# The leaky step of a graph attention layer: read from PSUM by VectorE in two operations, with its projection placed behind the second turn on TensorE

## The chip, the cores and the metric

One core of one Trainium2 chip runs the whole kernel. The metric is the device time of one execution in microseconds. TensorE (PE), VectorE (DVE), ScalarE (ACT), GpSimd (POOL) and the DMA queues run side by side, each in the order of its own program, and are held together by semaphores.

## The reference

Two-head graph attention on 4096 nodes of 128 features, then an output projection, a leaky ReLU, a residual and a layer norm:

```python
q = (x @ Wq).reshape(N, HEADS, DH)      # N = 4096, HEADS = 2, DH = DV = 64
k = (x @ Wk).reshape(N, HEADS, DH)
v = (x @ Wv).reshape(N, HEADS, DV)
scores = jnp.einsum('nhd,mhd->hnm', q * SCALE, k)
scores = jnp.where(adj[None, :, :] > 0, scores, NEG_INF)
attn = jax.nn.softmax(scores, axis=-1)
sat = jnp.einsum('hnm,mhd->nhd', attn, v).reshape(N, V_DIM)
out = jnp.concatenate([sat[:SIZE_U] @ weightr, sat[SIZE_U:] @ weightd], axis=0)
out = jax.nn.leaky_relu(out + bias, negative_slope=0.01)
x = _layernorm(x + out, axis=-1)
```

## The kernel before

The 4096 rows are cut into 32 tiles of 128 rows. A *slot* is one head of one tile: `unit = 2 * tile + h`, so each tile has a slot for head 0 and one for head 1. `pair(p)` writes four slots (two tiles); tiles 0 to 3 and tiles 30 and 31 are written out, and tiles 4 to 29 (26 of them) run in a hardware loop. Every engine has its own copy of this order, written out by hand.

All floating point matrices are held as a high and a low half-precision part. In the slot of `unit`:

- PE computes the masked scores for unit + 2, four pieces of 1024 keys (`score`, called by `ahead`, L664; each is 2 x 2 matmuls of 512 columns). It transposes the left half of the exponentials in two blocks of 1024 keys (`turn`, L674: 8 transposes each; the first block of a unit is turned at the end of the slot before, the second in the middle of the unit's slot). It multiplies transposed blocks by v (`attend_turned`, L680/681). The right half of the exponentials comes transposed by DMA (`attend_sent`, L680/681, two parts per slot).
- DVE adds the mask to a piece of scores, takes the row maximum (`mask_max`, L507, called by `take`), makes the low part of a turned block (`lower_turn`, L518), prepares masks (`mask_half`, L494) and does the small steps of the layer norm.
- ACT takes the high part of a turned block (`upper_turn`, L397, `p_hi`) and makes the exponentials of the next unit in two halves (`exps`, L391): part 1 is what POOL splits and the DMA transposes, part 0 is what PE turns.
- POOL splits part 1 into `d_parts` (`upper_send` L302, `lower_send` L307), adds x to the activated tile (`add_x` L320) and issues the loads of the adjacency (`load_adj` L296). SP issues the transposing DMA (`send`, L227).

The epilogue of a tile is spread over later slots. At the end of head 0's slot PE sums and turns the finished tile (`turn_sat` L709); in head 1's slot ACT copies it (`sat_copy` L409), PE projects it (`project_sat`, L717 and L718, four matmuls of 128 columns into the side columns of PSUM bank 7), ACT copies the projection to SBUF (`projection_copy` L414, tile `linear`); in the next head 0's slot DVE computes `active = max(0.01 * linear, linear)` (`leaky` L528), POOL adds x, DVE takes the statistics, and ACT writes the normalised tile in head 1's slot (`normalise` L420, which waits for DVE's `offset` L547).

PSUM holds one turned block at a time (`turned_probs`, two banks). A `turn` thus waits for `lower_turn` of the block before (`lo_ready`), and for the exponentials it reads (`probs_turn`); `upper_turn` waits for the `turn`.

Of the kernel before, what the change touches and what calls it, by code (L numbers as in the profile page):

```python
# [5 lines left out]
ALU = mybir.AluOpType  # L6
ACT = mybir.ActivationFunctionType
AX = mybir.AxisListType
F32 = mybir.dt.float32
# [4 lines left out]
P = 128  # L14
# [5 lines left out]
SLOPE = 0.01  # L20
# [9 lines left out]
def gnn_layer(nc, x, adj, wq, wk, wv, weightr, weightd, bias, out):  # L30
    N, D = x.shape
    TILES = N // P
# [17 lines left out]
    with ExitStack() as ctx:  # L50
        def sb(name, shape, dt):
            return ctx.enter_context(nc.sbuf_tensor(name, shape, dt))

        def sem(name):
            return ctx.enter_context(nc.semaphore(name))
# [31 lines left out]
        sat_cols = sb("sat_cols", [P, P], F32)  # L87
        linear = sb("linear", [P, P], F32)
        active = sb("active", [P, P], F32)
# [63 lines left out]
        sat_projected = sem("sat_projected")  # L153
        linear_ready = sem("linear_ready")
        active_ready = sem("active_ready")
# [224 lines left out]
        def _(act):  # L380
# [29 lines left out]

            def projection_copy(tile):
                act.wait_ge(sat_projected, tile + 1)
                wait(act, active_ready, tile)
                nc.scalar.copy(linear[:, :], ps[:, SAT + 1, SIDE_P:SIDE_P + P]).then_inc(linear_ready, 1)  # L414

            def normalise(tile, pairs_before, par):
# [32 lines left out]
            def pair(p, first, last):  # L449
                for k, h, r, unit, tile, end in slots(p, last):  # L450
# [7 lines left out]
                    if more:  # L458
                        exps(unit + 1, 1 - h, (r + h) % 2, 1)
                    if h == 1 and started:  # L460
                        projection_copy(tile - 1)
                    upper_turn(2 * unit + 1, 2 * k + 1)
# [15 lines left out]
            sat_copy(TILES - 1)  # L478
            projection_copy(TILES - 1)
            normalise(TILES - 2, PAIRS - 1, 0)  # L480
# [3 lines left out]
        def _(dve):  # L484
# [36 lines left out]
            def invert_sums(tile, par):  # L521
                dve.wait_ge(totals_ready, tile + 1)
                nc.vector.reciprocal(inverse[:, par, :], total[:, par, :]).then_inc(inverse_ready, 1)

            def leaky(tile):
                dve.wait_ge(linear_ready, tile + 1)
                wait(dve, resid_ready, tile)
                nc.vector.scalar_tensor_tensor(out=active[:, :], in0=linear[:, :], scalar=SLOPE, in1=linear[:, :],  # L528
                                               op0=ALU.mult, op1=ALU.max).then_inc(active_ready, 1)

# [80 lines left out]
            def pair(p, first, last):  # L611
                for k, h, r, unit, tile, end in slots(p, last):
# [10 lines left out]
                    elif h == 0 and not (first and r == 0) and not (last and r == 1):  # L623
                        mask_half(tile + 1, 1 - r, 1)
                    if h == 0 and not first:
                        leaky(tile - 2)
                    elif h == 1:
                        invert_sums(tile, r)
                    take(1)
                    take(2)  # L630
                    if h == 0 and not first:
                        statistics(tile - 2, r)
                    lower_turn(2 * unit + 1, 2 * k + 1)
                    take(3)
                    if h == 0 and not first:
# [13 lines left out]
            for t in (TILES - 2, TILES - 1):  # L649
                leaky(t)  # L650
                statistics(t, t % 2)
                mean_variance(t, t % 2)
                add_eps(t, t % 2)
                offset_of(t, t % 2)

        @block.tensor
        def _(pe):
# [26 lines left out]
            def attend_turned(n, s, unit, tile, h):  # L684
                i = s % TURNS
                pe.wait_ge(lo_ready, n + 1)
                if i == 0:
                    wait(pe, scaled, unit - 1)
                    if h == 1:
                        wait(pe, linear_ready, tile)  # L690
                for b in range(STEP * BLOCKS):
# [78 lines left out]
            def pair(p, last):  # L770
                first = isinstance(p, int) and p == 0
                for k, h, r, unit, tile, end in slots(p, last):
# [8 lines left out]
                    if begun:  # L781
                        attend_turned(2 * unit - 1, 2 * k - 1, unit - 1, tile - 1 + h, 1 - h)
                    ahead(2)
                    if h == 1 and not (first and r == 0):
                        project_sat(tile - 1)
                    turn(2 * unit + 1, 2 * k + 1, unit, h)
                    if begun:
# [47 lines left out]
```

## Time and profile before

| | |
|---|---|
| time, median of 3 executions | 630.14 us (629.63 to 631.22) |
| time of the profiled execution | 630.46 us |
| its span, first to last instruction | 628.8 us |
| PE, DVE, ACT, POOL busy | 93%, 87%, 76%, 72% of the span |
| granted TensorE clock, mean | 0.992 |

A row of a timeline has the start in us from the span's beginning, the duration in us, the engine, the line, the operation, output and inputs with their shape, the number of instructions merged, and in brackets the idle time just before with the instruction that ended it. PE is pipelined: of two neighbouring matmul rows the distance of the starts tells the time spent, not the printed duration. PEld is PE's weight load, SPq the queue of SyncE.

### The profile page before, as it was taken

Reading aid. Unit: us, or ns where it says so; the run is one execution under the profiler, and the core shown is the slowest. Engines: PE = TensorE matmul, PEld = TensorE weight load, DVE = VectorE, ACT = ScalarE, POOL = GpSimd, SP = SyncE. Lnnn points to the kernel's source line nnn. Section 1 sums busy time; section 2 is a strip of 40 time slices with the busy share of each in tenths; the row PEclk is TensorE's granted clock in tenths of the full one; section 3 lists DMA queues with packets and bytes.
Section 4 is the critical chain, followed back from the end, with each engine's and each line's share of the span. In section 5 each row is a group of like instructions: output and inputs, shape, how many; then the busy total and the mean of one; then the engine's idle time right before and its main releaser. Section 6 shows DMA issues by size and latency. Waiting matters only on the chain.

```text
span 628.8 us, 18297 instructions
## 1 busy us (share of the span) xinstructions
PE 586.7 (93%) x6530; PEld 438.3 (70%) x6530; DVE 548.9 (87%) x990; ACT 476.1 (76%) x631; POOL 453.5 (72%) x294
## 2 busy tenths in 40 slices
PE   6986999999999999999999999999999999999973
PEld 4454776777777777777777777777777777777762
DVE  4798999899999999999999999999999999999942
ACT  4556878787778787787778787877787887877771
POOL 1025877888778877787778777887778777887771
PEclk9998999999999999999999999999999999999997
DMA  8999999999999999999999999999999999999662
GB/s 184 210 213 204 185 181 187 175 177 180 189 175 176 185 187 178 172 183 186 181 175 183 181 188 175 175 179 190 176 175 183 185 183 173 183 179 186 119 126 60
DMA packets 285249, 111.39 MB, mean 177 GB/s; under 512 B 266800, under 2 KB 275760, under 8 KB 284720
## 3 DMA queue, kind: packets, MB, share of 16 engines
q1 hardware_dynamic: 276448, 77.61, 65.0%
q0 software_dynamic: 8784, 33.56, 33.9%
q8 instruction: 10, 0.16, 0.1%
q14 instruction: 7, 0.06, 0.0%
HBM read 69.73 MB, written 2.10 MB: 114 GB/s over the span
## 4 chain that ended last, share of the span: by engine, by line
PE 49%; issue 14%; ACT 12%; DVE 11%; DMA 7%; POOL 4%; DVEq 1%; POOLq 0%; SPq 0%; ACTq 0%
PE ps L664 18%; PE ps L674 14%; ACT rows L391 7%; PE ps L680 7%; DVE rows L507 5%; DMA dt_parts<-d_parts 5%; ACT p_hi L397 5%; PE ps L681 4%; DVE mask L494 3%; PE ps L709 3%; POOL resid L320 2%; DMA mask<-in_adj_dram 1%; POOL d_parts L307 1%; PE ps L755 1%; DMA x_rows<-in_x_dram 1%
## 5 line engine op out<-in xcount | busy, mean ns | idle before, releaser
L507 DVE CUSTOM_DVE_ANT_0 rows<-ps,mask 128x1024 f32<-128x1024 f32 x256 | 307.2, 1218 | 37.2 <-PE ps L674 27.8
L391 ACT ACTIVATE rows<-rows,shift,exp_scale 128x2048 f32<-128x2048 f32 x128 | 268.5, 2098 | 0.0
L307 POOL TENSOR_TENSOR d_parts<-rows,d_parts 128x2048 f16<-128x2048 f32 x64 | 262.3, 4098 | 1.8
L397 ACT CAST p_hi<-ps 128x1024 f16<-128x1024 f32 x128 | 129.0, 1008 | 58.9 <-PE ps L674 55.6
L518 DVE TENSOR_TENSOR p_lo<-ps,p_hi 128x1024 f16<-128x1024 f32 x128 | 155.9, 1218 | 16.0 <-ACT p_hi L397 15.7
L664 PE MATMUL ps<-k_split,q_hi 128*128 128x512 f16 x512 | 153.2, 381 | 11.4 <-DVE maxes L507 11.3
L302 POOL CAST d_parts<-rows 128x2048 f16<-128x2048 f32 x64 | 121.2, 1893 | 56.7 <-ACT rows L391 47.5
L664 PE MATMUL ps<-k_split,q_lo 128*128 128x512 f16 x512 | 152.7, 380 | 0.0
L674 PE MATMUL ps<-ident,rows 128*128 128x128 f32 x1024 | 136.9, 277 | 12.8 <-ACT rows L391 11.3
L674 PEld LDWEIGHTS ps<-ident,rows 128*128 128x128 f32 x1024 | 114.5, 141 | 47.2 <-issue 23.0
L680 PE MATMUL ps<-v_split,dt_parts 128*128 128x128 f16 x1024 | 103.8, 220 | 2.4 <-DMA dt_parts<-d_parts 2.4
L680 PE MATMUL ps<-v_split,p_hi 128*128 128x128 f16 x1024 | 104.1, 220 | 0.3 <-DVE p_lo L518 0.3
L681 PE MATMUL ps<-v_split,p_lo 128*128 128x64 f16 x1024 | 100.7, 193 | 0.0
L681 PE MATMUL ps<-v_split,dt_parts 128*128 128x64 f16 x1024 | 100.5, 193 | 0.0
L680 PEld LDWEIGHTS ps<-v_split,dt_parts 128*128 128x128 f16 x1024 | 90.2, 98 | 10.2 <-DMA dt_parts<-d_parts 2.8
L680 PEld LDWEIGHTS ps<-v_split,p_hi 128*128 128x128 f16 x1024 | 90.3, 98 | 7.7 <-DVE p_lo L518 0.5
L681 PEld LDWEIGHTS ps<-v_split,p_lo 128*128 128x128 f16 x1024 | 88.6, 98 | 7.9
L681 PEld LDWEIGHTS ps<-v_split,dt_parts 128*128 128x128 f16 x1024 | 88.6, 98 | 7.9
L664 PEld LDWEIGHTS ps<-k_split,q_lo 128*128 (+1 forms) x512 | 50.2, 98 | 60.9 <-issue 0.6
L320 POOL TENSOR_TENSOR resid<-active,x_rows 128x128 f32<-128x128 f32 x32 | 14.6, 456 | 79.5 <-DVE active L528 74.8
L384 ACT ACTIVATE shift<-top,neg_scale 128x1 f32<-128x1 f32 x64 | 18.6, 291 | 41.8 <-DVE top L514 41.8
L664 PEld LDWEIGHTS ps<-k_split,q_hi 128*128 (+1 forms) x512 | 34.8, 98 | 18.8 <-DVE maxes L507 17.1
(65 smaller groups left out, 441.1 us busy)
## 6 DMA issues: line engine op xcount, KB each, us to landing
x_cols<-in_adj_dram POOLq DMA_DIRECT2D x58, 512.0 KB, 6.7
mask<-in_adj_dram POOLq DMA_DIRECT2D x3, 1024.0 KB, 8.9
x_rows<-in_x_dram SPq DMA_DIRECT2D x4, 512.0 KB, 5.7
out_dram<-normed SPq DMA_DIRECT2D x32, 64.0 KB, 5.7
q_hi<-dt_parts SPq DMA_DIRECT2D x4, 256.0 KB, 11.7
q_lo<-dt_parts SPq DMA_DIRECT2D x4, 256.0 KB, 13.7
dt_parts<-d_parts SPq DMA_TRANSPOSE x64, 8.5
q_hi<-dt_parts SPq DMA_DIRECT2D x4, 192.0 KB, 5.2
```

The source lines that it names most:

```text
L302: nc.gpsimd.tensor_copy(d_parts[:, h, 0, :], rows[:, h, SEND_COLS]).then_inc(send_hi_ready, 1)
L307: nc.gpsimd.tensor_tensor(d_parts[:, h, 1, :], rows[:, h, SEND_COLS], d_parts[:, h, 0, :], ALU.subtract)\
L320: nc.gpsimd.tensor_tensor(resid[:, par, :], active[:, :], x_flat[:, bass.ds(t * P, P)], ALU.add)\
L391: nc.scalar.activation(rows[:, h, c], rows[:, h, c], ACT.Exp, bias=shift[:, h:h + 1], scale=exp_scale[:, :], accum_out=sums[:, par, h, par ...
L397: nc.scalar.copy(p_hi[:, s % 4, :], turned_probs).then_inc(hi_ready, 1)
L494: nc.vector.tensor_scalar(mask[:, par, c], src, 0.0, MASKED, ALU.is_le, ALU.mult).then_inc(masked, 1)
L507: nc.vector.tensor_tensor_reduce(out=rows[:, h, c], in0=wide_scores(par), in1=mask[:, tile_par, c], scale=1.0, scalar=2 * MASKED, op0=ALU. ...
L518: nc.vector.tensor_tensor(p_lo[:, s % 4, :], turned_probs, p_hi[:, s % 4, :], ALU.subtract)\
L664: last = nc.tensor.matmul(wide_scores(par)[:, i * CHUNK:(i + 1) * CHUNK], q[:, h, tile_cols], k_split[:, h, c], start=q is q_hi, stop=q is ...
L674: last = nc.tensor.transpose(turned_probs[:, b * P:(b + 1) * P], rows[:, h, c], ident[:, :])
L680: nc.tensor.matmul(ps[:, SAT + h, 0:2 * DH], hi, v, start=start, stop=False, skip_group_check=True)
L681: return nc.tensor.matmul(ps[:, SAT + h, 0:DH], lo, v[:, 0:DH], start=False, stop=stop, skip_group_check=True)
```

## The change

The leaky step no longer goes through ACT. In head 1's slot DVE multiplies the projection in PSUM by 0.01 into a new tile `sloped` (`slope`), and behind the next `lower_turn` takes the maximum of the projection in PSUM and `sloped` (`leaky`). ACT's `projection_copy` and DVE's operation in head 0's slot are gone. On PE `project_sat` stands behind the slot's `turn` instead of ahead of it, and PE's first use of bank 7 for the next tile waits for `active_ready` in place of `linear_ready`.

```diff
-            def projection_copy(tile):
-                act.wait_ge(sat_projected, tile + 1)
-                wait(act, active_ready, tile)
-                nc.scalar.copy(linear[:, :], ps[:, SAT + 1, SIDE_P:SIDE_P + P]).then_inc(linear_ready, 1)
...
                     if more:
                         exps(unit + 1, 1 - h, (r + h) % 2, 1)
-                    if h == 1 and started:
-                        projection_copy(tile - 1)
                     upper_turn(2 * unit + 1, 2 * k + 1)
...
+            def slope(tile):
+                dve.wait_ge(sat_projected, tile + 1)
+                nc.vector.tensor_scalar(sloped[:, :], ps[:, SAT + 1, SIDE_P:SIDE_P + P], SLOPE, None, ALU.mult)\
+                  .then_inc(sloped_ready, 1)
+
             def leaky(tile):
-                dve.wait_ge(linear_ready, tile + 1)
+                dve.wait_ge(sloped_ready, tile + 1)
                 wait(dve, resid_ready, tile)
-                nc.vector.scalar_tensor_tensor(out=active[:, :], in0=linear[:, :], scalar=SLOPE, in1=linear[:, :],
-                                               op0=ALU.mult, op1=ALU.max).then_inc(active_ready, 1)
+                nc.vector.tensor_tensor(active[:, :], ps[:, SAT + 1, SIDE_P:SIDE_P + P], sloped[:, :], ALU.max)\
+                  .then_inc(active_ready, 1)
...
-                    if h == 0 and not first:
-                        leaky(tile - 2)
-                    elif h == 1:
+                    if h == 1:
                         invert_sums(tile, r)
                     take(1)
                     take(2)
                     if h == 0 and not first:
                         statistics(tile - 2, r)
+                    elif h == 1 and not (first and r == 0):
+                        slope(tile - 1)
                     lower_turn(2 * unit + 1, 2 * k + 1)
+                    if h == 1 and not (first and r == 0):
+                        leaky(tile - 1)
                     take(3)
...
                     if h == 1:
-                        wait(pe, linear_ready, tile)
+                        wait(pe, active_ready, tile)
...
                     ahead(2)
+                    turn(2 * unit + 1, 2 * k + 1, unit, h)
                     if h == 1 and not (first and r == 0):
                         project_sat(tile - 1)
-                    turn(2 * unit + 1, 2 * k + 1, unit, h)
                     if begun:
                         attend_sent(unit - 1, 1 - h, tile - 1 + h, 0)
```

PE's instructions in the loop, in the middle of head 1's slot: the last matmuls of `ahead(2)`, then the projection, then the 8 transposes of the turn. The line numbers of the changed kernel are one higher here. Before:

```order
461 L664 MATMUL ps<-k_split,q_lo 128x512 x2
462 L717 ISA [waits sat_ready]
463 L717 MATMUL ps<-w_out,sat_cols 128x128
464 L718 MATMUL ps<-bias_rows,ident 128x128
465 L171 REGISTER_ALU [waits probs_turn]
466 L674 MATMUL ps<-ident,rows 128x128 [waits lo_ready]
467 L674 MATMUL ps<-ident,rows 128x128 x7
468 L699 REGISTER_ALU
```

And now:

```order
461 L665 MATMUL ps<-k_split,q_lo 128x512 x2
462 L171 REGISTER_ALU [waits probs_turn]
463 L675 MATMUL ps<-ident,rows 128x128 [waits lo_ready]
464 L675 MATMUL ps<-ident,rows 128x128 x7
465 L718 ISA [waits sat_ready]
466 L718 MATMUL ps<-w_out,sat_cols 128x128
467 L719 MATMUL ps<-bias_rows,ident 128x128
468 L700 REGISTER_ALU
```

The turn and the projection have changed places; nothing else of PE's order has moved.

DVE's instructions in the loop, the second half of head 1's slot, from `take(2)` to `offset_of`. Before:

```order
200 L507 ISA rows,maxes<-ps,mask 128x1024 [waits scored]
201 L507 ISA maxes 128x1
202 L517 REGISTER_ALU
203 L518 TENSOR_TENSOR p_lo<-ps,p_hi 128x1024 [waits hi_ready]
204 L177 REGISTER_ALU [waits turned]
205 L507 ISA rows,maxes<-ps,mask 128x1024 [waits scored]
206 L507 ISA maxes 128x1
207 L547 TENSOR_SCALAR offset<-moments,rstd 128x1 [waits rstd_ready]
```

And now:

```order
202 L499 ISA rows,maxes<-ps,mask 128x1024 [waits scored]
203 L499 ISA maxes 128x1
204 L519 TENSOR_SCALAR sloped<-ps 128x128 [waits sat_projected]
205 L509 REGISTER_ALU
206 L510 TENSOR_TENSOR p_lo<-ps,p_hi 128x1024 [waits hi_ready]
207 L525 TENSOR_TENSOR active<-ps,sloped 128x128 [waits resid_ready,sloped_ready]
208 L177 REGISTER_ALU [waits turned]
209 L499 ISA rows,maxes<-ps,mask 128x1024 [waits scored]
210 L499 ISA maxes 128x1
211 L544 TENSOR_SCALAR offset<-moments,rstd 128x1 [waits rstd_ready]
```

Two operations of 128 columns have come in, one on each side of `lower_turn`. In head 0's slot the operation L528 between `mask_half` and `take(1)` is gone.

## Rows read from the trace of the kernel before

**Rows 1.** One tile's stretch: length, PE busy (x), granted clock, DMA share, GB/s.

```profile
300.00:318.00 18.00, 17.49 (x202) 1.00 1.03 182
```

**Rows 2.** Who waited for whom: us in total, times, longest.

```profile
PE ps L674 <- ACT rows L391: 11.3, 32, 1.8
```

**Rows 3.** Timeline of PE over one tile and the next head 0's slot.

```profile
302.02 1.04 PE L674 MATMUL ps<-ident,rows 128*128 128x128 f32 x8
...
306.47 1.09 PE L674 MATMUL ps<-ident,rows 128*128 128x128 f32 x8
...
311.01 0.38 PE L717 MATMUL ps<-w_out,sat_cols 128*128 x2
...
311.46 1.04 PE L674 MATMUL ps<-ident,rows 128*128 128x128 f32 x8
...
314.55 0.60 PE L664 MATMUL ps<-k_split,q_hi 128*128 128x512 f16 x2
314.99 0.59 PE L664 MATMUL ps<-k_split,q_lo 128*128 128x512 f16 x2
315.83 1.09 PE L674 MATMUL ps<-ident,rows 128*128 128x128 f32 x8 [0.25 <-ACT rows L391]
...
319.84 1.04 PE L674 MATMUL ps<-ident,rows 128*128 128x128 f32 x8
...
324.22 1.09 PE L674 MATMUL ps<-ident,rows 128*128 128x128 f32 x8
```

**Rows 4.** Timeline of ACT in the same tile.

```profile
306.07 0.19 ACT L391 ACTIVATION_READ_ACCUMULATOR rows<-rows,shift,exp_scale 128x1 f32 x1
...
307.89 0.29 ACT L384 ACTIVATE shift<-top,neg_scale 128x1 f32<-128x1 f32 x1 [1.37 <-DVE top L514]
308.09 0.99 ACT L397 CAST p_hi<-ps 128x1024 f16<-128x1024 f32 x1
...
312.60 1.01 ACT L397 CAST p_hi<-ps 128x1024 f16<-128x1024 f32 x1 [0.68 <-PE ps L674]
...
315.51 0.19 ACT L391 ACTIVATION_READ_ACCUMULATOR rows<-rows,shift,exp_scale 128x1 f32 x1
...
316.26 0.49 ACT L420 ACTIVATE normed<-resid,offset,rstd 128x128 f32<-128x128 f32 x1 [0.30 <-DVE offset L547]
316.66 0.28 ACT L384 ACTIVATE shift<-top,neg_scale 128x1 f32<-128x1 f32 x1
```

**Rows 5.** Timeline of DVE in the same tile.

```profile
302.26 0.28 DVE L528 SCALAR_TENSOR_TENSOR active<-linear 128x128 f32<-128x128 f32 x1
302.71 1.23 DVE L507 CUSTOM_DVE_ANT_0 rows<-ps,mask 128x1024 f32<-128x1024 f32 x1 [0.16 <-issue]
...
305.21 1.21 DVE L518 TENSOR_TENSOR p_lo<-ps,p_hi 128x1024 f16<-128x1024 f32 x1
...
312.27 1.22 DVE L507 CUSTOM_DVE_ANT_0 rows<-ps,mask 128x1024 f32<-128x1024 f32 x1
...
313.65 1.23 DVE L518 TENSOR_TENSOR p_lo<-ps,p_hi 128x1024 f16<-128x1024 f32 x1 [0.15 <-ACT p_hi L397]
...
315.93 0.21 DVE L547 TENSOR_SCALAR offset<-moments,rstd 128x1 f32<-128x1 f32 x1
...
317.21 1.23 DVE L507 CUSTOM_DVE_ANT_0 rows<-ps,mask 128x1024 f32<-128x1024 f32 x1 [0.89 <-PE ps L674]
```

**Rows 6.** Groups of instructions by line: count, busy us, mean ns of one.

```profile
L597 DVE SCALAR_TENSOR_TENSOR p_lo<-ps,factors,p_hi 128x1024 f16<-128x1024 f32 x4 | 5.1, 1283 | 0.9 <-ACT p_hi L439 0.9
...
L597 DVE SCALAR_TENSOR_TENSOR q_lo<-ps,factors,q_hi 128x512 f16<-128x512 f32 x2 | 1.5, 750 | 0.8 <-ACT q_hi L435 0.8
```

**Rows 7.** The chain that ended last, near the start: start, us, what.

```profile
95.74 12.04 DMA dt_parts<-d_parts
```

**Rows 8.** Timeline of SP's queue: the transposing DMA's issue.

```profile
309.78 13.42 SPq L227 DMA_TRANSPOSE dt_parts<-d_parts  x2
```

**Rows 9.** The page's DMA issues: median us from issue to landing at the end.

```profile
dt_parts<-d_parts SPq DMA_TRANSPOSE x64, 8.5
```

More of the change, by code:

```diff
@@ L87, in gnn_layer @@
         sat_cols = sb("sat_cols", [P, P], F32)
-        linear = sb("linear", [P, P], F32)
+        sloped = sb("sloped", [P, P], F32)
         active = sb("active", [P, P], F32)
@@ L153, in gnn_layer @@
         sat_projected = sem("sat_projected")
-        linear_ready = sem("linear_ready")
+        sloped_ready = sem("sloped_ready")
         active_ready = sem("active_ready")
@@ L478, in _ @@
             sat_copy(TILES - 1)
-            projection_copy(TILES - 1)
             normalise(TILES - 2, PAIRS - 1, 0)
@@ L649, in _ @@
             for t in (TILES - 2, TILES - 1):
-                leaky(t)
+                if t == TILES - 1:
+                    slope(t)
+                    leaky(t)
                 statistics(t, t % 2)
```

## The prediction

> **What bounds the kernel now.** I read the page's shares first (table above): PE is busy 93% of the span, more than any other engine. In the steady part it is 17.49 of 18.00 us, at the full granted clock (1.00, its 2.4 GHz level) [rows 1]. So time can come only out of what PE loses. The view of waits names a loss that comes once per tile: a turn waits for ACT's exponentials, 32 times, 11.3 us in all [rows 2]. The timeline of PE shows where and how large it is. A tile has four turns; in the rows they start at 302.02 and 306.47 (head 0's slot), 311.46 and 315.83 (head 1's), and the next tile begins at 319.84 [rows 3]. The distances are 4.45, 4.99, 4.37 and 4.01, together 17.82 us; in the next tile the first is 4.38 (319.84 to 324.22), and that tile takes 17.75. Mean 17.785.
>
> The reader should see what fills each distance. Ahead of 315.83 the last score's second half starts at 314.99; the half before it took 0.44 (314.55 to 314.99), so PE is free at 315.42 and the turn starts 0.41 later. It waits for a chain: the turn at 311.46 must end before ACT's p_hi can start at 312.60, then come the exponentials, whose last instruction (315.51, 0.19 long) ends at 315.70 [rows 4], and 0.13 later PE goes on. That chain, turn to turn, is 4.37 us, and it starts when the middle turn starts. Just ahead of that turn stands the projection, from 311.01 to 311.46: 0.45 us of PE.
>
> **The projection behind the turn.** The turn of head 1's slot starts 0.45 earlier, and with it the ACT chain of 4.37. PE's own work from turn to turn was 315.42 - 311.46 = 3.96, and with the projection it is 4.41, just longer than the chain. So the distance 4.99 becomes 4.54 and the 4.37 becomes 4.41: 0.41 less per tile. PE's work is only reordered; the projection fills the hole.
>
> **The leaky step out of head 0's slot.** DVE's operation starts at 302.26 and the next take at 302.71 [rows 5], so up to 0.45 comes out of DVE there; I count 0.36, since a register step of 0.16 may stay in part. What does it give? In the first tile of the rows the second turn of head 0 (306.47) follows DVE's lower part (305.21 + 1.21 = 306.42) at 0.05, while ACT's exponentials end at 306.07 + 0.19 = 306.26 and would allow 306.39. So 0.08 comes back there. In the other tile of a pair the distance is 4.38 already, which is ACT's chain: nothing. Mean 0.04 per tile. The rest of those 0.36 us is slack for DVE, needed below.
>
> **The two new operations.** No row shows a 128-column DVE operation out of PSUM. Upper bound by the nearest PSUM rows: 1283 ns at 1024 columns and 750 at 512 [rows 6] give 1.04 ns per column and 217 ns beside it, so 350 ns for 128 columns. Lower bound: the SBUF form of the same width lasts 0.28 [rows 5]. Neighbouring instructions overlap: the take at 302.71 lasts 1.23, but DVE's rows of that size follow each other at 1.14 to 1.15, so about 0.08 less counts in the stream. One operation thus takes 0.20 to 0.27; I take 0.21, nearest to the row of this width, and 0.42 for both. Below 0.20 nothing in the rows points. The Trainium skill, "VectorE: DVE Perf Modes", errata section, says a VectorE instruction pays 58 cycles beside its elements from SBUF but 120 from PSUM; as an estimate by that page each operation would take 0.26 us and both 0.52, a rule that speaks against reading the projection twice from PSUM. The sum below goes by the rows.
>
> Where do these 0.42 lie? I set the first turn at 302.02 as before. The second is at 306.39, the third at 310.93, the fourth at 315.34. DVE runs without a pause from take(1) of head 0 on, so it is 0.36 earlier: the take at 312.27 starts at 311.91, and the slope at 313.06 (1.15 on). The projection then ended before 312.6 (turn from 310.93, 0.87 long, then 0.45 and some 0.2 for the last matmul to come out), so the slope doesn't wait; margin 0.5. It covers the 0.15 that lower_turn idles now for p_hi [rows 5]: lower_turn starts at 313.27, the new leaky at 314.41, take(3) at 314.62, the offset at 315.76 (before: 315.93). Behind the offset ACT's normalise is queued, behind that the shift and the next p_hi: 0.33 later, 0.40 later [rows 4], and 0.20 later (307.89 to 308.09), so p_hi starts at 316.69. The turn that it reads ends soon enough (315.34 + 1.20 = 316.54). DVE's lower_turn wants to follow take(0), which starts 1.38 behind PE's turn (315.83 to 317.21), at 316.72, so lower_turn at 317.87, for which p_hi must start by about 316.82. Slack 0.13, and 0.05 more until PE's next turn would be held up. So at 0.42 for both the DVE work costs nothing; the cover is used up at about 0.6, and from there each 0.1 us costs 0.1 us per tile. PE's new wait for active_ready (the attend at the slot's end, some 316.3) sees the leaky step end at 314.7: no cost, and behind it queue only PE's own matmuls.
>
> ACT's copy (0.27) was in ACT's idle time ahead of p_hi at 312.60 (0.68 idle behind it) [rows 4]: its removal is worth nothing. POOL's add_x no longer waits for DVE, so the splitting in head 0's slot and its DMA move up by about half a microsecond. The sent blocks are not late now: issued at 309.78 [rows 8], needed when PE is through the turn of 319.84, at 320.7, which is 10.9 us.
>
> **The sum.** The new tile is 4.37 + 4.54 + 4.41 + 4.01 = 17.33 against 17.785: 0.455 us less, in the loop's 26 tiles 11.8 us. Tiles 3 and 30, written out, have the same holes; I give them 0.4 each, 0.8 us. For tiles 0 to 2 I count nothing, since a DMA of 12.04 us [rows 7] sets the pace there; at the end ACT's copy and DVE's one operation become two DVE operations, nothing either. Sum 12.6 us: the profiled execution's 630.46 becomes 617.9 (its span 628.8 becomes 616.2). That execution is 0.3 above the median of the runs, 630.14; against the median the time is 617.5. I say 617.6.
>
> **The rivals.**
>
> *DVE takes back part.* If each new operation brings an idle stretch of 0.16 to 0.2 for its registers and waits, as the one at 302.71 has [rows 5], both cost 0.79 instead of 0.42, 0.19 above the cover of 0.6. Then p_hi of head 0's slot is late, then lower_turn, then PE's turn: 0.19 x 26 = 4.9 us back, 622.5. Against it: the new instructions carry their waits themselves, and one has 1.2 us of lower_turn ahead of it. The 0.52 worked out from the Trainium skill's page "VectorE: DVE Perf Modes" would stay inside the cover.
>
> *The DMA queues already set the pace.* Their share is 1.03 over a tile [rows 1]. If they were full, 17.785 us per tile would stay and PE would wait for dt_parts instead of for ACT: 630. Against it: PE has 2.4 us between the landing and the use at the usual 8.5 us [rows 9], and the stretch shows 182 GB/s in 18 us, where the new pace asks for 187.
>
> *Slower: POOL's earlier work makes the transposes collide with the adjacency loads.* POOL now issues the load and the split parts earlier, and a transposing DMA under such load took 12.04 us at the start [rows 7]. The limit is 10.9 us from issue to use. If one of a tile's two took 12.04, PE would wait 1.1 us per tile, more than the 0.455 won: +0.69 x 26 = 17.9, 648. It decides from 11.4 us of landing time on. Against it: the loads stay one per slot, as now.
>
> **The numbers.** Forecast 0.70; DVE takes back part 0.12; DMA sets the pace 0.10; slower 0.06; 0.02 for a larger gain than PE's order allows by these rows. The forecast's own range is 615.5 to 620.5 (the 0.36 taken as 0.45 or 0.25, tiles 1 and 2 giving 0.4 each, or 0.1 us per tile less). The range for 8 in 10 takes in the DVE rival up to 0.85 for both operations: 615.2 to 624.5. About 0.3% (1.9 us) is what a measurement can tell from no change. Faster 0.80, within it 0.12, slower 0.08: the forecast and the DVE case lie beyond it, less 0.02 for stronger forms of the DVE case, which go to the other two.
>
> **What would show it.** Right: per tile 17.3 us between projections; the wait of the turn for ACT's exponentials nearly gone in head 1's slot, still there in head 0's; POOL's wait for DVE's active gone; slope with no idle time before it. Wrong: a wait of DVE's lower_turn for ACT's p_hi in head 0's slot (DVE rival); PE waiting for dt_parts (DMA); slope waiting for PE's projection, which would mean that I have placed DVE too late.

## The result and the profile after

The changed kernel takes 625.49 us (median, 624.38 to 629.5) against 630.62 us (629.63 to 633.15) of the kernel before on the same chip. The ratio is 0.9916, 95% interval 0.99 to 0.9932. That is 5.1 us less, where the prediction had 12.6 less and nothing above 624.5 in its range. The profiled execution takes 624.86 us, 5.6 less than the one of before, with a span of 623.0 us and a mean granted clock of 0.994 (before 0.992), so the clock is the same to 0.002.

In all rows of after, line numbers are those of the changed kernel: turn L675, projection L718 and L719, `take` L499, `lower_turn` L510, `mask_half` L486, slope L519, leaky L525, offset L544, `top_of` (the small reduction that closes a slot's maxima) L506. The same 18 us window as in [rows 1], with the busy time of PE, PEld, DVE, ACT and POOL in this order:

```profile
300.00:318.00 18.00, 17.58 (x212) 13.40 (x210) 17.02 (x32) 13.89 (x19) 14.20 (x10) 1.00 1.03 181
```

DVE is busy 17.02 of 18.00 us (16.51 in the same window before). PE's idle time has shrunk, and DVE is left with hardly any. PE's timeline over one tile and a half (start, duration):

```profile
312.81 1.05 PE L675 MATMUL ps<-ident,rows 128*128 128x128 f32 x8
316.79 1.04 PE L675 MATMUL ps<-ident,rows 128*128 128x128 f32 x8
321.29 1.09 PE L675 MATMUL ps<-ident,rows 128*128 128x128 f32 x8
325.83 1.04 PE L675 MATMUL ps<-ident,rows 128*128 128x128 f32 x8
326.70 0.39 PE L718 MATMUL ps<-w_out,sat_cols 128*128 x2
330.24 1.05 PE L675 MATMUL ps<-ident,rows 128*128 128x128 f32 x8
334.47 1.09 PE L675 MATMUL ps<-ident,rows 128*128 128x128 f32 x8
```

The two distances in head 1's slot are as forecast: 321.29 to 325.83 is 4.54, and 325.83 to 330.24 is 4.41 (in [rows 3] 4.99 and 4.37). The miss is in head 0's slot. Forecast were 4.01 and 4.37, together 8.38. In the tile of the first rows they are 3.98 and 4.50, together 8.48. In the next tile the first is 4.23 (330.24 to 334.47) and the second 4.67 (to 339.14), together 8.90. The tiles alternate so through the whole loop, 17.43 us and 17.85 us, against a forecast of 17.33. The excess is 0.10 in one and 0.52 in the other; 13 pairs of tiles make 8.1 us of it. The forecast gain of 12.6 less 8.1 is 4.5, near the 5.1 measured.

The waits (who waited for whom: us in total, times, longest), the turn's wait first, which answers to [rows 2]:

```profile
PE ps L675 <- ACT rows L391: 3.7, 5, 1.8
DVE sloped L519 <- PE ps L719: 5.4, 2, 3.8
POOL resid L320 <- DVE active L525: 8.9, 2, 4.8
DVE rows L499 <- DVE mask L486: 8.3, 26, 0.4
PEld ps L675 <- DVE p_lo L510: 21.4, 53, 0.7
```

PE's wait for the exponentials is down from 11.3 us to 3.7, the slope waits for the projection only twice in the program, and POOL waits for `active` twice instead of once per tile (8.9 us, before 74.8). What is new stands in the last two rows. Once per tile of the loop a `take` is shown waiting for the mask that DVE itself has just made, and PE's weight loads for the turn wait for DVE's `lower_turn` 53 times, 21.4 us (before 27 times, 10.6 us). In head 0's slot DVE sets the pace. The DMA does not: its landing time, the answer to [rows 9], is almost unchanged.

```profile
dt_parts<-d_parts SPq DMA_TRANSPOSE x64, 8.6
```

DVE's timeline around the slots' border shows where the time goes. First the border that has no loop jump in it, between 312 and 322 us:

```profile
313.73 0.16 DVE L506 TENSOR_REDUCE top<-maxes 128x1 f32<-128x4 f32 x1
314.21 1.22 DVE L499 CUSTOM_DVE_ANT_0 rows<-ps,mask 128x1024 f32<-128x1024 f32 x1 [0.32 <-PE ps L675]
...
315.43 1.23 DVE L510 TENSOR_TENSOR p_lo<-ps,p_hi 128x1024 f16<-128x1024 f32 x1
316.57 0.68 DVE L486 TENSOR_SCALAR mask<-x_cols 128x2048 bf16<-128x2048 bf16 x1
317.53 1.23 DVE L499 CUSTOM_DVE_ANT_0 rows<-ps,mask 128x1024 f32<-128x1024 f32 x1 [0.27 <-DVE mask L486]
```

Then the second half of the next head 1's slot, with the two new operations, and the border behind it, which is where DVE's loop jumps back:

```profile
328.23 0.28 DVE L519 TENSOR_SCALAR sloped<-ps 128x128 f32<-128x128 f32 x1
328.43 1.21 DVE L510 TENSOR_TENSOR p_lo<-ps,p_hi 128x1024 f16<-128x1024 f32 x1
329.56 0.28 DVE L525 TENSOR_TENSOR active<-ps,sloped 128x128 f32<-128x128 f32 x1
329.76 1.21 DVE L499 CUSTOM_DVE_ANT_0 rows<-ps,mask 128x1024 f32<-128x1024 f32 x1
...
331.13 0.16 DVE L506 TENSOR_REDUCE top<-maxes 128x1 f32<-128x4 f32 x1
332.05 1.22 DVE L499 CUSTOM_DVE_ANT_0 rows<-ps,mask 128x1024 f32<-128x1024 f32 x1 [0.76 <-PE ps L675]
...
334.33 0.68 DVE L486 TENSOR_SCALAR mask<-x_cols 128x2048 bf16<-128x2048 bf16 x1
335.38 1.22 DVE L499 CUSTOM_DVE_ANT_0 rows<-ps,mask 128x1024 f32<-128x1024 f32 x1 [0.36 <-DVE mask L486]
```

And the same places in the kernel before, where 299.38 is the first `take` behind the jump and 317.21 [rows 5] the one at the border without it:

```profile
298.34 0.16 DVE L514 TENSOR_REDUCE top<-maxes 128x1 f32<-128x4 f32 x1
299.38 1.23 DVE L507 CUSTOM_DVE_ANT_0 rows<-ps,mask 128x1024 f32<-128x1024 f32 x1 [0.88 <-PE ps L674]
...
301.67 0.68 DVE L494 TENSOR_SCALAR mask<-x_cols 128x2048 bf16<-128x2048 bf16 x1
...
316.16 0.16 DVE L514 TENSOR_REDUCE top<-maxes 128x1 f32<-128x4 f32 x1
...
319.49 0.69 DVE L494 TENSOR_SCALAR mask<-x_cols 128x2048 bf16<-128x2048 bf16 x1
320.09 0.29 DVE L528 SCALAR_TENSOR_TENSOR active<-linear 128x128 f32<-128x128 f32 x1
320.46 1.22 DVE L507 CUSTOM_DVE_ANT_0 rows<-ps,mask 128x1024 f32<-128x1024 f32 x1
```

Four things are to be seen. **The price was right:** from the start of either new operation to the next row is 0.20 (328.23 to 328.43, 329.56 to 329.76). **The freed time is not there:** in the tile without the jump, mask_half ends at 317.25 and the next `take` starts at 317.53, 0.28 later, with nothing between them. Before, the leaky step stood in that place, and the distance was 0.28 as well (320.18 to 320.46). In the tile behind the jump it is 0.37 (335.01 to 335.38), and before it was 0.36 (302.35 to 302.71 [rows 5]). From the start of head 0's first `take` to the start of its second turn nothing is gained therefore: behind the jump 7.09 before (299.38 to 306.47 [rows 3]) and 7.09 after (332.05 to 339.14); in the other tile 7.01 before (317.21 to 324.22) and 7.08 after (314.21 to 321.29).

**ACT's chain is a little late in the tile without the jump:** these last 0.07 us stand ahead of `lower_turn`, which starts 1.22 behind the `take` (314.21 to 315.43) and not 1.15 as before (317.21 to 318.36). It starts when ACT's p_hi has ended, and ahead of p_hi stands ACT's `normalise` (L415), which waited for DVE's `offset`:

```profile
313.82 0.49 ACT L415 ACTIVATE normed<-resid,offset,rstd 128x128 f32<-128x128 f32 x1 [0.92 <-DVE offset L544]
...
314.41 0.99 ACT L397 CAST p_hi<-ps 128x1024 f16<-128x1024 f32 x1
```

**The jump shows:** at the border without it the `take` starts 1.40 behind PE's turn (312.81 to 314.21; before 1.38, 315.83 to 317.21). At the other it starts 1.81 behind (330.24 to 332.05), 0.92 after the start of `top_of`. The profile puts the 0.76 us of idle time there down to PE, but the turn is 1.05 long and had ended at 331.29, as had `top_of`; whatever DVE does in those 0.76 us, PE was done. Before, the jump could not be told from the rows: from `top_of` to the `take` it was 1.04 with it (298.34 to 299.38) and 1.05 without it (316.16 to 317.21).

### The profile page after: what moved, and what is told of

The parts are those of the page before. It is cut to its first block, busy times and chain, and to the rows that moved or that the text cites. A ratio compares the mean times of both kernels' runs of the same rounds, so it can differ in the third digit from the quotient of the medians.

```text
span 623.0 us, 18266 instructions
## 1 busy us (share of the span) xinstructions
PE 582.8 (94%) x6530; PEld 434.2 (70%) x6530; DVE 554.7 (89%) x1022; ACT 463.9 (74%) x599; POOL 453.5 (73%) x294
## 4 chain that ended last, share of the span: by engine, by line
PE 47%; DVE 18%; issue 16%; DMA 9%; ACT 4%; POOL 3%; DVEq 2%; SPq 1%; POOLq 0%; ACTq 0%
PE ps L665 19%; PE ps L675 9%; DVE rows L499 9%; PE ps L681 8%; DMA dt_parts<-d_parts 4%; PE ps L682 4%; DVE p_lo L510 3%; DVE mask L486 3%; POOL d_parts L307 3%; DMA q_lo<-dt_parts 2%; PE ps L710 2%; ACT rows L391 2%; DMA mask<-in_adj_dram 1%; DMA x_rows<-in_x_dram 1%; DVE active L525 1%
## 5 line engine op out<-in xcount | busy, mean ns | idle before, releaser
L499 DVE CUSTOM_DVE_ANT_0 rows<-ps,mask 128x1024 f32<-128x1024 f32 x256 | 307.1, 1218 | 32.7 <-PE ps L675 17.6
L307 POOL TENSOR_TENSOR d_parts<-rows,d_parts 128x2048 f16<-128x2048 f32 x64 | 262.2, 4097 | 1.8
L510 DVE TENSOR_TENSOR p_lo<-ps,p_hi 128x1024 f16<-128x1024 f32 x128 | 155.7, 1217 | 8.0 <-ACT p_hi L397 7.9
L675 PEld LDWEIGHTS ps<-ident,rows 128*128 128x128 f32 x1024 | 113.7, 141 | 45.2 <-DVE p_lo L510 21.4
L675 PE MATMUL ps<-ident,rows 128*128 128x128 f32 x1024 | 136.6, 277 | 6.7 <-ACT rows L391 3.7
L486 DVE TENSOR_SCALAR mask<-x_cols 128x2048 bf16<-128x2048 bf16 x58 | 39.9, 688 | 0.0
```

The source lines that it names most:

```text
L307: nc.gpsimd.tensor_tensor(d_parts[:, h, 1, :], rows[:, h, SEND_COLS], d_parts[:, h, 0, :], ALU.subtract)\
L486: nc.vector.tensor_scalar(mask[:, par, c], src, 0.0, MASKED, ALU.is_le, ALU.mult).then_inc(masked, 1)
L499: nc.vector.tensor_tensor_reduce(out=rows[:, h, c], in0=wide_scores(par), in1=mask[:, tile_par, c], scale=1.0, scalar=2 * MASKED, op0=ALU. ...
L510: nc.vector.tensor_tensor(p_lo[:, s % 4, :], turned_probs, p_hi[:, s % 4, :], ALU.subtract)\
L675: last = nc.tensor.transpose(turned_probs[:, b * P:(b + 1) * P], rows[:, h, c], ident[:, :])
```

## The experiments

All times are against the kernel before on the same chip (630.6 to 630.9 us), and "tiles" are the distances of the projections in the loop.

**The hole behind the mask.** My theory was that the leaky step had been free where it stood, since the `take` behind `mask_half` waits for the mask in any case. The rival was that the 0.36 us had been freed and that the new operations cost more than 0.20 each. Two kernels add an operation whose result nobody reads, of the same form, over 128 columns, to the changed kernel's head 0's slot: one behind the mask, where the leaky step stood, the other ahead of it.

```diff
                         mask_half(tile + 1, 1 - r, 1)
+                        nc.vector.scalar_tensor_tensor(out=filler[:, :], in0=ident[:, :], scalar=SLOPE, in1=ident[:, :],
+                                                       op0=ALU.mult, op1=ALU.max)
```

> The changed kernel with one more DVE operation of 128 columns (0.21 us in the stream, its result unused) between mask_half and take(1) in head 0's slot, where the old leaky step stood. Theory: take(1) waits there for the mask just made, 0.28 to 0.36 us, so the operation costs nothing, 625.5 us (within 0.8). Rival, DVE is simply full: 0.21 us per tile, 26 to 28 tiles, 631 us.

Measured: 628.0 us (625.49 to 631.62), ratio 0.9962 (0.9947 to 0.9977). In the profile the turn distances are those of the changed kernel (4.23 and 4.67, 3.97 and 4.50), so in the steady tiles the filler costs nothing. The median of the time missed the expectation by 2.5 us. One tile of the profile is 19.29 us long instead of 17.85, and there the filler lasted 1.98:

```profile
545.29 0.68 DVE L487 TENSOR_SCALAR mask<-x_cols 128x2048 bf16<-128x2048 bf16 x1
545.89 1.98 DVE L623 SCALAR_TENSOR_TENSOR filler<-ident 128x128 f32<-128x128 f32 x1
547.79 1.21 DVE L500 CUSTOM_DVE_ANT_0 rows<-ps,mask 128x1024 f32<-128x1024 f32 x1
```

POOL's timeline at the same time:

```profile
545.82 1.90 POOL L303 CAST d_parts<-rows 128x2048 f16<-128x2048 f32 x1 [1.42 <-ACT rows L392]
```

The filler ends (547.87) just behind POOL's operation (547.72). So the hole took the filler as expected, and a second effect, which the experiments further down come back to, can cost time beside it. The profiled execution, of 625.49 us, is the fastest of the twelve; that the slower ones hold the filler more often is not shown, but the third filler below speaks for it.

> The changed kernel with the same extra DVE operation, now ahead of mask_half in head 0's slot. Theory: outside the hole DVE sets the pace in head 0's slot of every tile, so it costs 0.21 us per tile, 631 us. Rival, PE and ACT still set the pace and DVE has slack, as I had predicted: 625.5 us.

Measured: 630.39 us, ratio 1.0002 (0.9982 to 1.0022), tiles 18.05 and 17.63, thus 0.20 each more than the changed kernel. The same operation costs 0.20 us per tile ahead of the mask and, where POOL does not hold it up, nothing behind it.

Since the filler of the first kernel had been held beside POOL, a third one used an operation with one input, a `bn_stats` over 128 columns, in the same place behind the mask.

> The changed kernel with an extra bn_stats of 128 columns (one input in SBUF, result unused) behind mask_half in head 0's slot, in place of the two-input filler. Theory: it fits into the wait for the mask, and unlike an operation with two inputs in SBUF it isn't held up by a POOL operation that has just started: 625.5 us, 0.992 of before. Rival, the filler's own time cost the 2.5 us between the filler kernel's median and the changed kernel's: 628 us again.

Measured: 625.5 us (623.62 to 629.16), ratio 0.9928 (0.9902 to 0.9954), tiles 17.85 and 17.43: the changed kernel's own. The hole takes a short operation free of charge.

**Closing the hole.** The mask could also be made elsewhere, at the end of head 1's slot behind `top_of`.

```diff
-                    elif h == 0 and not (first and r == 0) and not (last and r == 1):
-                        mask_half(tile + 1, 1 - r, 1)
...
+                    if h == 1 and not last:
+                        mask_half(tile + 2, r, 1)
```

> The changed kernel with mask_half of part 1 moved from head 0's slot to the end of head 1's slot before, behind top_of. Theory: this takes the mask's 0.6 us and the wait of 0.3 behind it out of the path from take(0) to the second turn in head 0's slot, and lets DVE's jump back of the loop run under the mask; a pair takes about 35.0 instead of 35.28 us, 622 us (range 620 to 623.5). Rival, DVE is full by the sum of its work wherever it stands: 625.5 us.

Measured: 662.56 us, ratio 1.0503 (1.049 to 1.0517). This was a plain miss. DVE's and POOL's timelines, in this order:

```profile
313.34 2.48 DVE L486 TENSOR_SCALAR mask<-x_cols 128x2048 bf16<-128x2048 bf16 x1
```

```profile
311.14 4.09 POOL L307 TENSOR_TENSOR d_parts<-rows,d_parts 128x2048 f16<-128x2048 f32 x1
```

The mask takes 2.48 us in place of 0.68: it starts beside POOL's long operation and ends (315.82) 0.59 after that one does (315.23). The hole itself did close: in head 0's slot the `take` starts 1.14 after `lower_turn` (316.88 to 318.02), as close as two such operations follow each other elsewhere. The new place of the mask, not the closed hole, decides this kernel's time.

**Each half of the change by itself.** First PE's new order alone: the kernel before, with the projection behind the turn and ACT's copy later in the slot to fit, behind the exponentials of part 0; DVE as before.

```diff
                     if more:
                         exps(unit + 1, 1 - h, (r + h) % 2, 1)
-                    if h == 1 and started:
-                        projection_copy(tile - 1)
                     upper_turn(2 * unit + 1, 2 * k + 1)
                     if more:
                         exps(unit + 1, 1 - h, (r + h) % 2, 0)
+                    if h == 1 and started:
+                        projection_copy(tile - 1)
...
+                    turn(2 * unit + 1, 2 * k + 1, unit, h)
                     if h == 1 and not (first and r == 0):
                         project_sat(tile - 1)
-                    turn(2 * unit + 1, 2 * k + 1, unit, h)
```

> The kernel before with only PE's order changed (projection behind the turn); ACT's copy is kept, behind the exponentials of part 0 so that it is not ahead of p_hi, and DVE's one leaky operation stays in head 0's slot. Theory: DVE then has 0.4 us less in head 1's slot and its leaky step lies in the wait for the mask; a pair takes about 35.1 us, 623.5 us (range 622 to 625). Rival, the gain of the change came from taking ACT's copy away: 630 us.

Measured: 618.53 us (617.49 to 619.52), ratio 0.9806 (0.9792 to 0.9821). It is the fastest of all kernels here, 7.0 us below the changed one, and 5 us below what was expected of it. PE's turns and projections:

```profile
306.40 1.04 PE L674 MATMUL ps<-ident,rows 128*128 128x128 f32 x8
307.28 0.39 PE L717 MATMUL ps<-w_out,sat_cols 128*128 x2
310.81 1.05 PE L674 MATMUL ps<-ident,rows 128*128 128x128 f32 x8
314.79 1.04 PE L674 MATMUL ps<-ident,rows 128*128 128x128 f32 x8
319.16 1.09 PE L674 MATMUL ps<-ident,rows 128*128 128x128 f32 x8
323.70 1.04 PE L674 MATMUL ps<-ident,rows 128*128 128x128 f32 x8
324.58 0.39 PE L717 MATMUL ps<-w_out,sat_cols 128*128 x2
```

The distances are 4.41, 3.98, 4.37 and 4.54: 17.30 from projection to projection, and 17.45 in the tile behind the jump. DVE's timeline in head 0's slot has the leaky step where the hole is:

```profile
314.44 0.68 DVE L494 TENSOR_SCALAR mask<-x_cols 128x2048 bf16<-128x2048 bf16 x1
315.04 0.28 DVE L528 SCALAR_TENSOR_TENSOR active<-linear 128x128 f32<-128x128 f32 x1
315.40 1.22 DVE L507 CUSTOM_DVE_ANT_0 rows<-ps,mask 128x1024 f32<-128x1024 f32 x1
```

From the mask's end (315.12) to the `take` is 0.28, with an operation in it; in the changed kernel it was 0.28 (317.25 to 317.53) with none. The expectation gave back too little: about 0.2 us per pair of tiles against the changed kernel's 35.28, where the pair here is 0.53 shorter (34.75). The series further down shows why.

The other half: DVE's two operations and no ACT copy, PE's order as before (the edit is shown against the changed kernel, as are those that follow).

```diff
-                    turn(2 * unit + 1, 2 * k + 1, unit, h)
                     if h == 1 and not (first and r == 0):
                         project_sat(tile - 1)
+                    turn(2 * unit + 1, 2 * k + 1, unit, h)
```

> The change without its part on PE: the two DVE operations in head 1's slot, no copy on ACT, but the projection again ahead of the turn. Theory: the gain comes from PE's order alone; before, DVE idles 0.89 us ahead of head 0's first take, so two operations of 0.2 fit: 630.5 us (629.5 to 632). Rival, part of the gain came from ACT's or POOL's relief: 627 us.

Measured: 630.72 us, ratio 1.001 (0.9996 to 1.0025), tiles 17.74 and 17.89. The DVE part alone, with ACT's copy gone, gains nothing. PE's order alone gains 12 us with ACT's copy still there, nearly all that was forecast without it, so the copy was worth next to nothing. With both parts, 7 of the 12 are gone.

**The loop jump.** The changed kernel again, with DVE's loop taking two pairs of tiles per round, so half of the jumps go.

```diff
-            with dve.Fori(2, PAIRS - 1) as p:
-                pair(p, False, False)
+            pair(2, False, False)
+            with dve.Fori(0, (PAIRS - 4) // 2) as q:
+                pair(2 * q + 3, False, False)
+                pair(2 * q + 4, False, False)
```

> The changed kernel with DVE's loop written as two pairs per round (pair 2 ahead of it), so that its jump back comes 6 times instead of 13. Theory: behind the jump the first take starts 0.76 us after the last operation, 0.40 later than PE's turn would allow; 7 jumps less give 2.8 us, 622.7 us (621.5 to 624). Rival, the 0.76 is a wait for the turn, as the profile names it, or DVE is full by its work: 625.5 us.

Measured: 623.81 us (623.22 to 625.0), ratio 0.9899 (0.988 to 0.9917). The tiles run 17.95, 17.43, 17.46, 17.43: only the one behind a jump that is left is long. DVE's jump is the cause of the long tiles. The gain is 1.7 us against the changed kernel where 2.8 were expected: a jump that goes gives back 0.39 (17.85 to 17.46), but one over the longer body costs 0.10 more (17.95), which makes 7 x 0.39 - 6 x 0.10 = 2.1 us.

**Less DVE work in head 1's slot.** PE's new order, and one DVE copy of the projection in head 1's slot, with the leaky step from that copy back behind the mask:

```diff
-                nc.vector.tensor_scalar(sloped[:, :], ps[:, SAT + 1, SIDE_P:SIDE_P + P], SLOPE, None, ALU.mult)\
-                  .then_inc(sloped_ready, 1)
+                wait(dve, active_ready, tile)
+                nc.vector.tensor_copy(linear[:, :], ps[:, SAT + 1, SIDE_P:SIDE_P + P]).then_inc(linear_ready, 1)
...
-                nc.vector.tensor_tensor(active[:, :], ps[:, SAT + 1, SIDE_P:SIDE_P + P], sloped[:, :], ALU.max)\
-                  .then_inc(active_ready, 1)
+                nc.vector.scalar_tensor_tensor(out=active[:, :], in0=linear[:, :], scalar=SLOPE, in1=linear[:, :],
+                                               op0=ALU.mult, op1=ALU.max).then_inc(active_ready, 1)
...
-                    if h == 1:
+                    if h == 0 and not first:
+                        leaky(tile - 2)
+                    elif h == 1:
...
-                    if h == 1 and not (first and r == 0):
-                        leaky(tile - 1)
```

> The changed kernel with a different split of the leaky step: in head 1's slot DVE only copies the projection to SBUF (one operation), and one operation on the copy in head 0's slot, right behind mask_half, makes the leaky step. Theory: the second one lies in the wait for the mask and costs nothing, so DVE's path is 0.21 us shorter in head 1's slot: at most 0.28 per tile and pair side less, 3 to 4 us, 622 us (621 to 623.5). Rival, DVE's work counts wherever it stands: 625.5 us.

Measured: 621.71 us (621.12 to 622.49), ratio 0.9863 (0.9843 to 0.9883), tiles 17.65 and 17.30. With the others of PE's new order this makes a series:

| DVE operations in head 1's slot for the projection | tile behind the jump | the other tile | time |
|---|---|---|---|
| none (PE's order alone) | 17.45 | 17.30 | 618.53 |
| one (copy on DVE) | 17.65 | 17.30 | 621.71 |
| two (the change) | 17.85 | 17.43 | 625.49 |

Behind the jump each operation costs its 0.20 in full, while in the other tile the first is free and only the second costs 0.13. These 0.13 can be read off: the first `take` starts 1.40 behind PE's turn and not 1.34 as with none, which is 0.06, and `lower_turn` waits its 0.07 for p_hi.

**The fast order and two pairs per round.** Would the kernel of PE's order alone gain from fewer jumps?

> The kernel with only PE's order changed (copy on ACT behind the exponentials, one leaky operation on DVE in head 0's slot) and DVE's loop of two pairs per round. Theory: of its two tiles the one behind the jump takes 17.45 us, the other 17.30; 7 jumps less give 1.0 us: 617.5 us. Rival, the longer tile has another cause than the jump: 618.5 us, the same as without it.

Measured: 619.12 us (618.06 to 619.62), ratio 0.9809 (0.979 to 0.9828), no better than 618.53. Four tiles run 17.30, 17.39, 17.30 and 17.55 to 17.59. The jump that goes saves 0.06, and the one that stays costs at least 0.10 more, as a jump over the longer body did in the kernel with two pairs too (17.95 instead of 17.85). So of the 0.15 by which the tile behind the jump is longer in this order, the jump makes only 0.06; the other 0.09 is as large as the difference between the two gaps behind the mask (0.37 and 0.28), but no run shows that as its cause.

**Which operations POOL holds up.** Two kernels, timed once each, with one operation more than the changed kernel behind `top_of`, at the end of head 1's slot, where the mask had been held: one input (`bn_stats`), or two (`tensor_tensor`).

```diff
+                    if h == 1 and not last:
+                        nc.vector.bn_stats(filler[:, :], ident[:, :])
```

> The changed kernel with an extra bn_stats (one input in SBUF, 128 columns, result unused) behind top_of in head 1's slot, where POOL is in its 4.1 us operation. Theory: only operations that read SBUF through both inputs, or the mask's fast form, are held by POOL; this one lasts 0.29 us. Behind the top it delays the jump back and the first take by up to 0.21 each: 628 us. Rival, the mask lasted 2.48 us there because anything at that place is held: 1.5 to 2.5 us for this one too.

Measured: 625.58 us, tiles 17.88 and 17.42. DVE's rows:

```profile
330.98 0.16 DVE L507 TENSOR_REDUCE top<-maxes 128x1 f32<-128x4 f32 x1
331.05 0.28 DVE L642 BATCH_NORM_STATS2 filler<-ident 128x6 f32<-128x128 f32 x1
331.92 1.23 DVE L500 CUSTOM_DVE_ANT_0 rows<-ps,mask 128x1024 f32<-128x1024 f32 x1 [0.59 <-issue]
```

It lasts 0.28, though POOL's operation runs from 328.78 for 4.10 us: it is not held. Nor did it cost the time that I had expected. From `top_of` to the `take` is 0.94 here and 0.92 without it, so the filler lies under the jump. So the 0.76 us are no fixed pause behind the last operation: with one operation more the idle time shrinks by nearly as much (0.59).

```diff
+                    if h == 1 and not last:
+                        nc.vector.tensor_tensor(filler[:, :], ident[:, :], ident[:, :], ALU.max)
```

> As e10 with a tensor_tensor of 128 columns whose inputs are both in SBUF (result unused). Theory: it is held until POOL's operation ends, 1.5 to 2.5 us instead of 0.28, and the time comes near that of the kernel with the mask there, 655 to 665 us. Rival, the mask there waited for its adjacency data or is slow for itself: 0.28 us and 628 us.

Measured: 702.73 us, tiles 20.36 to 20.41. The direction is as expected, the size larger. DVE's rows, then POOL's:

```profile
329.65 2.01 DVE L642 TENSOR_TENSOR filler<-ident 128x128 f32<-128x128 f32 x1
...
333.86 2.15 DVE L487 TENSOR_SCALAR mask<-x_cols 128x2048 bf16<-128x2048 bf16 x1
```

```profile
327.39 4.09 POOL L308 TENSOR_TENSOR d_parts<-rows,d_parts 128x2048 f16<-128x2048 f32 x1
...
333.58 1.89 POOL L303 CAST d_parts<-rows 128x2048 f16<-128x2048 f32 x1 [1.60 <-ACT rows L392]
```

The filler with two inputs waits out POOL's operation (331.66 against 331.48). It also shifts head 0's slot so that the mask falls beside POOL's next one, and is held as well: 2.15 instead of 0.68. That is the second loss that the expectation lacked.

## Why the prediction was wrong

**Right:** PE bounds the kernel, and the projection behind the turn fills PE's hole (4.99 and 4.37 became 4.54 and 4.41). PE's order alone gives 12.3 us (630.86 to 618.53), the forecast of 12.6 nearly whole. The price of the new operations was right too, 0.20 us each against 0.21. They last 0.28 out of PSUM, like the SBUF form [rows 5], not 0.35; the estimate of 0.26 worked out from the Trainium skill, "VectorE: DVE Perf Modes", is near that duration, but what counts in the stream is 0.20, so both cost 0.40 and not the 0.52 by that page. ACT's copy was worth next to nothing, POOL's wait for `active` went, the slope never waits in the loop, and the DMA does not set the pace. The slower rival did not occur either: `dt_parts` lands in 8.6 us.

**Wrong, first:** the step "The leaky step out of head 0's slot". Of the 0.45 us between the row at 302.26 and the `take` at 302.71 I counted 0.36 as DVE time that comes free. None of it does. The `take` needs the mask that ends at 302.35, and starts 0.28 us after such a mask in one tile of a pair and 0.36 in the other, whether or not a short operation stands between (the kernel before, the fillers, PE's order alone). The row at 302.71 names no wait for the mask, since the operation in between had covered it; I read the step's duration and not what stood ahead of it. The forecast had the `take` 0.33 behind the turn in the middle of head 0's slot (302.02 to 302.35); it came at 0.74 (316.79 to 317.53). From there to `offset` DVE took 13.37 us (317.53 to 330.90) against a forecast of 13.41, so the late start is the whole difference. The cover of 0.6, under which two operations at 0.42 were put down as free, had the 0.36 in it. Without it 0.24 is left for operations that take 0.40. In the tile without the jump 0.13 is lost by the series above, half of it in the very chain that the forecast had followed with a slack of 0.13: offset, `normalise`, shift, p_hi, `lower_turn`.

**Wrong, second:** the cover was worked out at one border, one whose `take` has 0.89 us of waiting for PE ahead of it [rows 5], and the loop's jump has no term in the sum. Between two pairs DVE's program jumps back, and the `take` behind the jump starts no sooner than about 0.92 us after `top_of`. Before, it came 1.04 after it, waiting for PE, so the jump lay hidden with 0.12 to spare. The change took this cover away from both sides: PE's turn comes 0.41 earlier, and `top_of` comes 0.15 later behind head 0's second turn (9.69, 306.47 to 316.16, before; 9.84, 321.29 to 331.13, after), which is what is left of the two operations' 0.40 once `lower_turn` no longer idles there. So the `take` comes at 1.81 behind the turn and not at 1.40, and each of the new operations costs its whole 0.20 in this tile.

How much is each mistake worth? By tiles, the jump makes the difference between 17.85 and 17.43, 0.42 x 13 = 5.5 us, and the other 0.10 x 26 = 2.6 us is lost with no jump. But the two do not simply add up. Had the 0.36 us really come free, the `take` behind the jump would have stood at about 1.45 (an estimate, 1.81 - 0.36; no run shows it), near the 1.41 of PE's order alone (328.11 to 329.52), whose tile takes 17.45. It took both to make the tile 0.52 too long.

So the first rival named the right engine and slot, "DVE takes back part", but neither cause; its own, idle stretches for the registers of the new instructions, does not occur (no idle time is shown at L519 or L525 in the rows above), and its 622.5 us fell short. Of the signs that I had named, the slope with no idle time before it and the end of POOL's wait came true. The turn's wait for ACT's exponentials was to stay in head 0's slot and is gone there too, since `lower_turn` now comes later than they do.

What stays open is what exactly DVE does during the jump. By the Trainium skill, "Advanced Engine Details and Errata", section "Control Flow Timing", a compare-and-branch takes about 108 ns; the row here has 760 ns without work, so the branch alone would not explain it. That a jump over a body twice as long costs 0.10 more may point to the fetching of instructions, but no experiment separated it.

## What to carry to other kernels

Before an operation is taken out or moved, look at what the instruction behind it would wait for without it: here a short operation between a mask and the `take` that reads it, on the same engine, was free, and its removal freed nothing. Before work is added to an engine with slack, check the slack at every iteration border as well, in the rows just behind the loop's jump: a wait for another engine may be covering it. And a change made of two parts is worth costing as two kernels: here the part that pays (PE's order) is best without the other.

## What the hardware showed unexpectedly

- The `take` that needs the mask made just before it starts 0.27 to 0.37 us after the mask's end, while neighbours with no such wait overlap by 0.08. One short operation fits in between without cost.
- The jump back of DVE's loop: 0.92 us from the start of the last small operation to the first `take`, with one short operation in it nearly free (0.94), and about 0.1 more when the body is twice as long.
- DVE beside POOL: a mask of 0.68 us took up to 2.53, and two-input operations of 0.28 us took 1.98 to 2.01 us in the rows shown, until POOL's running operation ended. Where that came in every tile, the kernel took 6% (the mask) and 12% (the filler, which brought the mask along) more than the changed kernel. The one-input `bn_stats` was not held, nor was the leaky step of the changed kernel at 329.56 with one of its two inputs in PSUM (0.28, while POOL's L307 ran from 328.94 for 4.10). This is what the Trainium skill, "SBUF — State Buffer", section "Who interferes with whom", says: DVE and GpSimd share a pair of ports, and a DVE operation that needs it, in a two-port mode or with two SBUF inputs, blocks until the other engine's operation is over. The traces agree.
